# A Mamba-like mixer on one core: the decay of the state's output applied by VectorE in a bank of its own, the gate's product on GpSimd

## What was changed

The queries stay as they are. For c > 0 TensorE writes the state's product into bank 3, ahead of the product within the chunk, which alone goes to bank 0. VectorE multiplies bank 3 by `ecs` into a new tile `y` in SBUF, and adds bank 0 to it; for c = 0 it copies bank 0 to `y`. ScalarE squares `y` instead of the bank. The gate's product, which VectorE did as it read the bank, is now GpSimd's, from `y`, at the end of its step. `ecs` holds each head's row on that head's 64 partitions, so half the elements in a partition, loaded by two transfers, which wait for VectorE's product of the step before. On GpSimd `dtx2` moves ahead of `differences`, and `scaled` ahead of `causal` for c = 0.

```diff
--- before.py
+++ after.py
@@ -461,7 +461,8 @@
         L = [sb(f"L{i}", [128, 2, B, 128]) for i in range(2)]
         BT = [sb(f"BT{h}", [128, B, 128]) for h in range(2)]
         dtx, dtx2, S, Sdl = (sb(n, [128, B, 2, P]) for n in ("dtx", "dtx2", "S", "Sdl"))
-        ecs = sb("ecs", [128, 2, B, 128])
+        ecs = sb("ecs", [128, B, 128])
+        y = sb("y", [128, B, 128])
         rsB = sb("rsB", [128, B, 128])
         ms, r0, rn = (sb(n, [128, 128]) for n in ("ms", "r0", "rn"))
 
...
@@ -614,6 +616,8 @@
                     if h == 0:
                         wait(pe, s.S_done, p * (CH - 1) + c)
                     wait(pe, s.masked_done, 2 * g)
+                    if h:
+                        wait(pe, s.y_kept, g)
                     for b in range(B):
                         mm = pe.matmul(bank[2 + h][:, b * 128:(b + 1) * 128], buf[BB0 + 2 * h][:, b, q],
                                        buf[BC0 + 2 * h][:, b, q], start=True, stop=True)
@@ -624,7 +628,7 @@
 
                 if c == 0:
                     wait(pe, s.piece_final, p * NC + 10)
-                wait(pe, s.sq_done, g)
+                wait(pe, s.y_kept, g)
                 for b in range(B):
                     mm = pe.transpose(bank[0][:, b * 128:(b + 1) * 128], buf[BX][:, b, q], m.ident[:, :])
                 mm.then_inc(s.xT_ready, 1)
@@ -642,19 +646,19 @@
                     proj(NP // 2 * (p + 1), used, i, slot)
 
 
+
                 wait(pe, s.masked_done, 2 * g + 2)
                 wait(pe, s.dtx_done, g + 1)
                 if c > 0:
                     wait(pe, s.S_done, p * (CH - 1) + c)
-                    wait(pe, s.decayed, p * (CH - 1) + c)
+                    for b in range(B):
+                        for h in range(2):
+                            mm = pe.matmul(bank[3][h * P:(h + 1) * P, b * 128:(b + 1) * 128], S[:, b, h, :],
+                                           buf[BC0 + 2 * h][:, b, q], start=True, stop=True)
                 for b in range(B):
                     for h in range(2):
                         mm = pe.matmul(bank[0][h * P:(h + 1) * P, b * 128:(b + 1) * 128], dtx[:, b, h, :], L[c % 2][:, h, b, :],
-                                       start=True, stop=(c == 0))
-                    if c > 0:
-                        for h in range(2):
-                            mm = pe.matmul(bank[0][h * P:(h + 1) * P, b * 128:(b + 1) * 128], S[:, b, h, :],
-                                           buf[BC0 + 2 * h][:, b, q], start=False, stop=True)
+                                       start=True, stop=True)
                 mm.then_inc(s.y_ready, 1)
 
                 if c < CH - 1:
@@ -775,8 +779,8 @@
                             .then_inc(s.BT_done, 1)
                 for k in (1, 2):
                     if k == 2:
-                        wait(act, s.y_done, g + 1)
-                        act.activation(squares(c), both(bank[0]), ACT.Square).then_inc(s.sq_done, 1)
+                        wait(act, s.y_kept, g + 1)
+                        act.activation(squares(c), y[:, :, :], ACT.Square).then_inc(s.sq_done, 1)
                     if more:
                         n, i, slot, uses = args(k)
                         tap(1 - u, n, i, slot)
@@ -879,7 +883,16 @@
                 conv_of(0)
                 conv_of(1)
                 wait(dve, s.y_ready, g + 1)
-                dve.tensor_tensor(m.ynT[u][:, :, q], both(bank[0]), m.conv[u][BZ][:, :, q], ALU.mult).then_inc(s.y_done, 1)
+                wait(dve, s.sq_done, g)
+                wait(dve, s.y_gated, g)
+                if c > 0:
+                    k = p * (CH - 1) + c
+                    wait(dve, s.ecs_loaded, 32 * k)
+                    dve.tensor_tensor(y[:, :, :], both(bank[3]), ecs[:, :, :], ALU.mult).then_inc(s.y_decayed, 1)
+                    wait(dve, s.y_decayed, k)
+                    dve.tensor_tensor(y[:, :, :], both(bank[0]), y[:, :, :], ALU.add).then_inc(s.y_kept, 1)
+                else:
+                    dve.tensor_copy(y[:, :, :], both(bank[0])).then_inc(s.y_kept, 1)
                 if c < CH - 1:
                     wait(dve, s.sadd_ready, p * (CH - 1) + c + 1)
                     if c > 0:
@@ -969,42 +982,46 @@
 
 
                 wait(pool, s.rsB_loaded, 32 * g)
+                wait(pool, s.y_gated, g)
                 yn = m.ynT[u][:, :, c * 128:(c + 1) * 128]
                 pool.tensor_tensor(yn, yn, rsB[:, :, :], ALU.mult).then_inc(s.yn_done, 1)
 
-            def decay(p, u, c):
-
-
-                at = conv_tile[u][:, BC0:BC1 + 1:2, :, c * 128:(c + 1) * 128]
-                wait(pool, s.ecs_loaded, 16 * (p * (CH - 1) + c))
-                wait(pool, s.scores_ready, 2 * (p * CH + c) + 2)
-                pool.tensor_tensor(at, at, ecs[:, :, :, :], ALU.mult).then_inc(s.decayed, 1)
+            def gated(u, c, g):
+
+                wait(pool, s.y_kept, g + 1)
+                at = slice(c * 128, (c + 1) * 128)
+                pool.tensor_tensor(m.ynT[u][:, :, at], y[:, :, :], m.conv[u][BZ][:, :, at], ALU.mult).then_inc(s.y_gated, 1)
 
             def step(it, p, u, c, more):
                 g = p * CH + c
                 prev = not first(it, u, c)
                 if prev:
                     newton(g)
-                if c > 0:
-                    decay(p, u, c)
                 if c < CH - 1:
-                    differences(p, u, c + 1)
-                    wait(pool, s.diff_sub, g + 2)
+                    if c == 0:
+                        wait(pool, s.pair_tabs, p + 1)
                     wait(pool, s.dtx_done, g + 1)
                     pool.tensor_tensor(dtx2[:, :, :, :], dtx[:, :, :, :], spread(tab_of(u, 1, c)), ALU.mult)\
                         .then_inc(s.dtx2_done, 1)
-                    causal(c + 1)
+                    differences(p, u, c + 1)
+                    wait(pool, s.diff_sub, g + 2)
                     if c > 0:
                         wait(pool, s.S_done, p * (CH - 1) + c)
                         pool.tensor_tensor(Sdl[:, :, :, :], S[:, :, :, :], spread(tab_of(u, 2, c)), ALU.mult)\
                             .then_inc(s.sdl_done, 1)
+                    elif prev:
+                        scaled(g, 1 - u, CH - 1)
+                    causal(c + 1)
+                    if c > 0:
+                        scaled(g, u, c - 1)
                 elif more:
                     differences(p + 1, 1 - u, 0)
                     wait(pool, s.diff_sub, g + 2)
-                if prev:
-                    scaled(g, u if c else 1 - u, (c - 1) % CH)
+                if c == CH - 1:
+                    scaled(g, u, c - 1)
                 if c == CH - 1 and more:
                     causal(0)
+                gated(u, c, g)
 
             def trip(it, last=False):
                 for u in range(2):
@@ -1049,9 +1066,10 @@
 
             def load_ecs(p, c):
 
-                wait(sp, s.decayed, p * (CH - 1) + c - 1)
-                sp.dma_start(ecs[:, :, :, :], erows_dram[2 * p:2 * p + 2, :, c * 128:(c + 1) * 128].partition_broadcast(128))\
-                    .then_inc(s.ecs_loaded, 16)
+                wait(sp, s.y_decayed, p * (CH - 1) + c - 1)
+                for h in range(2):
+                    sp.dma_start(ecs[h * P:(h + 1) * P, :, :], erows_dram[2 * p + h, :, c * 128:(c + 1) * 128].partition_broadcast(P))\
+                        .then_inc(s.ecs_loaded, 16)
 
             def spread_roots(g):
```

More of the change, by code:

```diff
@@ L476, in mixer @@
                  "piece_final", "pair_tabs", "rows_stored", "cs_loaded0", "cs_loaded1", "diff_sub", "diff_ready", "exp_done", "scores_ready", "masked_done", "xT_ready",
-                 "dtx_done", "dtx2_done", "BT_ready", "BT_done", "ecs_loaded", "decayed", "y_ready",
+                 "dtx_done", "dtx2_done", "BT_ready", "BT_done", "ecs_loaded", "y_decayed", "y_ready",
+                 "y_kept", "y_gated",
                  "y_done", "sadd_ready", "sdl_done", "S_done", "sq_done", "ss_ready", "ms_done", "rn_log", "r0_done", "rn_chain", "rs_done",
```

## The computation

```python
def _L0_attn_ref(x, Win, Wout, A_log, dt_bias, conv_w_x, conv_w_b, conv_w_c):
    ...
    xc = jax.nn.silu(_causal_conv(x_ssm, conv_w_x))
    Bc = jax.nn.silu(_causal_conv(Bm, conv_w_b))
    Cc = jax.nn.silu(_causal_conv(Cm, conv_w_c))
    A = -jnp.exp(A_log)
    decay = jnp.exp(dt * A)
    dtx = dt[..., None] * xc

    def step(h, inp):
        dec_t, dtx_t, B_t, C_t = inp
        h = dec_t[..., None, None] * h + dtx_t[..., None] * B_t[:, :, None, :]
        y = jnp.einsum('bhpn,bhn->bhp', h, C_t)
        return (h, y)
    ...
    y = y * jax.lax.rsqrt(jnp.mean(y * y, axis=-1, keepdims=True) + 1e-06)
    y = y * jax.nn.silu(z)
    return y.reshape(B, T, H * P) @ Wout.T
```

## Baseline

| | |
|---|---|
| time, median of 3 runs | 2104.87 us (2098.14 to 2111.92) |
| profiled execution | 2107.98 us, span 2106.2 us |
| TensorE busy | 1841.4 us, 87% of the span |
| VectorE busy | 1370.7 us, 65% |
| ScalarE busy | 1062.6 us, 50% |
| GpSimd busy | 822.7 us, 39% |
| mean granted TensorE clock | 0.948 of full speed |

### One profiled run, no edit

How to read it: one execution, slowest core, us unless ns; L and a number is a source line. 1 busy time by engine, 2 the same in 40 slices (tenths; PEclk the granted TensorE clock), 3 DMA queues, 4 the chain that set the end, 5 groups by cost and what they waited for, 6 DMA issues and landing times. The chain is left out here.

```text
span 2106.2 us, 32957 instructions
## 1 busy us (share of the span) xinstructions
PE 1841.4 (87%) x11624; PEld 1480.9 (70%) x11624; DVE 1370.7 (65%) x2041; ACT 1062.6 (50%) x1800; POOL 822.7 (39%) x818
## 2 busy tenths in 40 slices
PE   6888998998998998998989987478897989898997
PEld 5666777777777777777777766366675667676765
DVE  4657777877877777687777762377764555545553
ACT  2446656666656666566566562111104644545462
POOL 3015445545444545444455355110002443434341
PEclk9889999999999999999999997679997999999999
DMA  4102222233232233232222222500001000000000
GB/s 126 44 16 63 79 84 74 76 85 81 63 86 82 66 80 84 66 85 71 82 73 80 65 76 61 191 0 1 0 0 37 1 1 12 1 10 0 11 1 11
DMA packets 175482, 111.85 MB, mean 53 GB/s; under 512 B 8720, under 2 KB 172208, under 8 KB 175024
## 3 DMA queue, kind: packets, MB, share of 16 engines
q1 hardware_dynamic: 175344, 109.91, 18.8%
HBM read 107.00 MB, written 2.88 MB: 52 GB/s over the span
## 5 line engine op out<-in xcount | busy, mean ns | idle before, releaser
L828 DVE SCALAR_TENSOR_TENSOR conv<-piece,w,conv 128x1022 f32<-128x1022 f32 (+2 forms) x480 | 612.3, 1278 | 161.1 <-ACT conv L726 149.6
L77 PE MATMUL piece<-xnT_hi,w_hi 128*128 128x512 f32 x768 | 326.5, 425 | 9.8 <-DVE conv L828 8.5
L79 PE MATMUL piece<-xnT_hi,w_lo 128*128 128x512 f32 x768 | 308.1, 401 | 0.0
L78 PE MATMUL piece<-xnT_lo,w_hi 128*128 128x512 f32 x768 | 307.8, 401 | 0.0
L1899 DVE TENSOR_REDUCE at_nm<-at_S 128x1 f32<-128x128 f32 (+3 forms) x256 | 119.5, 486 | 190.5 <-PE at_S L1691 189.9
L959 POOL TENSOR_TENSOR rn<-r 128x128 f32<-128x128 f32 x64 | 25.7, 402 | 517.1 <-ACT r L746 517.1
L726 ACT ACTIVATE conv<-piece,w 128x1024 f32<-128x1024 f32 x160 | 177.6, 1110 | 93.4 <-PE piece L79 93.4
L737 ACT ACTIVATE conv<-conv 128x1024 f32<-128x1024 f32 x160 | 169.3, 1058 | 98.2 <-DVE conv L828 97.5
L1819 ACT ACTIVATE at_P<-at_S,at_nm 128x128 f32<-128x128 f32 (+3 forms) x256 | 136.1, 532 | 160.0 <-DVE at_nm L1899 159.1
L77 PEld LDWEIGHTS piece<-xnT_hi,w_hi 128*128 128x128 f32 x768 | 150.1, 195 | 44.0 <-DVE conv L828 14.2
L79 PEld LDWEIGHTS piece<-xnT_hi,w_lo 128*128 128x128 f32 x768 | 148.7, 194 | 34.3
(11 more groups left out here) (266 smaller groups left out, 4065.6 us busy)
## 6 DMA issues: line engine op xcount, KB each, us to landing
L<-cs_rows SPq DMA_DIRECT2D x64, 512.0 KB, 5.1
ecs<-ecs_rows SPq DMA_DIRECT2D x48, 512.0 KB, 5.5
rsB<-rs_rows SPq DMA_DIRECT2D x128, 128.0 KB, 3.1
w<-in_w_pack SPq DMA_DIRECT2D x16, 778.0 KB, 4.9
conv<-in_x SPq DMA_DIRECT2D x8, 512.0 KB, 5.5
conv<-in_d_w SPq DMA_DIRECT2D x2, 1024.0 KB
wo<-in_w_out SPq DMA_DIRECT2D x8, 256.0 KB, 2.8
mi_ew<-in_expert_w SPq DMA_DIRECT2D x1, 2048.0 KB
```

Source lines behind the costliest of these rows:

```text
L77: pe.matmul(out, w[0], x[0], start=first, stop=False)
L78: pe.matmul(out, w[0], x[1], start=False, stop=False)
L79: return pe.matmul(out, w[1], x[0], start=False, stop=last)
L828: dve.scalar_tensor_tensor(dst, piece[slot][:, :, 0:T - k], tap_w(u, ch, TAPS - 1 - k), dst, ALU.mult, ALU.add)\
```

## A guess before measuring

TensorE was taken to set the mixer's pace, busy 551 of 600 us. Of at most 69 us freed from waits for GpSimd, half was to survive VectorE's added work: 35 us, so 2070 us, range 2044 to 2096 us.

## Timing with the edit

The changed kernel takes 2123.43 us (median of 4 runs, 2119.61 to 2129.54), the kernel before 2101.51 us (median of 4, 2086.61 to 2111.92). The two profiled executions lie closer together than the medians, with spans of 2106.2 and 2117.7 us.

What follows compares the result with a forecast made beforehand.

Steps and rivals of the forecast that it cites:

- TensorE sets the pace, so what counts is its idle time: Mixer: TensorE busy 551 of 600 us, VectorE 447, GpSimd 291; what counts is how much of TensorE's 49 idle us goes.
- Both waits for GpSimd should nearly vanish: TensorE's waits in the mixer stretch, y products for the decay (21.9 us) and state's addition for dtx2 (12.8 us), nearly vanish.
- At most 69 us come free, and half survives: Over the mixer's 64 steps, removed GpSimd waits free at most 2 x 34.7 = 69 us; an estimated half, 35 us, survives.
- Added work on VectorE hurts only where VectorE is last, and in the steps with an output product TensorE has work enough to cover it: VectorE's second operation on y delays the squares, 33 us of work; TensorE covers it in output-product steps, not the other half.
- The way to the other side: VectorE's chain limits nearly all steps, eats the freed 69 us, adds about 20 us net: 2125 us; slower by over 1%: 0.06.

## Review

### Why the prediction was wrong

**The main cause.** The forecast was 2070 us, with 2044 to 2096 as its range; the kernel took 2123.4. The change makes VectorE do one operation of 0.68 us more in 48 of 64 steps, 33 us of work, and most of what is added to VectorE's step lengthens the step; the waits for GpSimd that the change removed were worth about 4 us. The changed kernel with one operation in place of two (the state's part of y left out, the start of VectorE's loop where the whole change has it) took 0.9993 of the time before (0.9973 to 1.0013); with both operations the ratio is 1.0122 (1.0093 to 1.015). The difference, 0.0129 of 2100 us, is 27 us for the second operation, four fifths of its price. The two ratios come from different sessions, each beside the kernel before; from their intervals I estimate 20 to 34 us.

**"TensorE sets the pace, so what counts is its idle time": this step failed.** It was read from busy times, 551 of 600 us for TensorE against 447 for VectorE. The 551 us are no error: TensorE was idle 48.7 us. But idle time taken away in one place came back in another: TensorE was idle 53.2 us of the 600 with the whole change, and 45.5 with GpSimd's decay left out of the kernel before and nothing else changed. And VectorE's 153 idle us could not take in the added work. Half of them lie in a ring: TensorE computes a piece into one of two buffers, ScalarE applies the first tap, VectorE the other three (3.9 us in one run), and only then is the buffer free for TensorE. VectorE's largest wait before was for that first tap, and ahead of the tap ScalarE waited for the piece's last matmul:

```profile
DVE conv L828 <- ACT conv L726: 74.9, 49, 2.4
ACT conv L726 <- PE piece L79: 36.6, 27, 3.5
```

(waits of the kernel before in the stretch 400 to 1000 us: total us, times, longest). So two engines can each look partly idle while the ring as a whole has little room. That the ring is what takes the gain back is argued from the code and these waits. The Trainium skill, "Perfetto Trace Analysis", section "Identifying the Most-Contended Engine", warns that matmul busy time is a poor measure of TensorE's headroom and that the share of weight loads is one of the better ones. This trace agrees in part. By weight loads TensorE was busy 456 of 600 us before, 76%, next to VectorE's 447 us, 75%: by that measure TensorE did not stand out as the one engine that sets the pace. But the 76% do not mean a spare quarter: the loads of a piece take 0.19 us and start 0.23 us apart, so with its matmuls back to back (648.1 to 650.6 us of the kernel before) TensorE's weight loads were busy 2.05 of 2.5 us, 82%.

**"Both waits for GpSimd should nearly vanish": right.** The y products' wait went from 21.9 to 0.0 us and the state addition's from 12.8 to 0.0, in a stretch of 600 us.

**"At most 69 us come free, and half survives": the mis-sized term.** With GpSimd's decay left out of the kernel before, and nothing added anywhere, the same two waits were also 0.0, and the kernel took 0.9977 of its time (0.9952 to 1.0001): about 4 us, not 69 and not 35. The idle time moved to where TensorE waits for VectorE, ahead of a piece, from 5.0 to 23.3 us in the stretch, and to the mean square, which waits for the squares of VectorE's y, from 7.2 to 17.1. I saw this coming for one kind of step, where y is read behind a convolution that began late, but took the wait to be local to that step and halved the gain by estimate. Over a trip of eight steps nearly all of the gain was taken back: without the decay the trip fell by 0.6 us of 148.7, where a trip's share of the 69 us is nearly 9; one step fell by 1.3 us and the next two rose by 0.3 and 0.5.

**"Added work on VectorE hurts only where VectorE is last, and in the steps with an output product TensorE has work enough to cover it": this failed too.** The four steps of a trip with an output product grew from 79.6 to 80.8 us together, no less than the other four, from 69.1 to 70.1. Two of them lost most of all: chunks 2 and 3 of the second pair grew from 19.69 to 20.86 us and from 18.57 to 20.09 us, while chunk 1 fell from 22.36 to 21.03. The delay was looked for on the path from y to the squares. An idle operation of 0.68 us in 48 steps, added to the kernel before, gave a ratio of 1.0121 (1.0084 to 1.0158) ahead of y, and 1.0117 (1.0079 to 1.0155) at the end of VectorE's step, off that path. Where it stands makes no difference that was measured. In both kernels part of this was VectorE's code fetching at the start of its loop; with the loop moved to another place in the program the operation ahead of y gave 1.0095 (1.0066 to 1.0124), 20 of its 33 us. That it delays the next convolutions and with them the buffers is the likely path, not a measured one: in that kernel TensorE's wait ahead of a piece grew only from 5.0 to 6.3 us in the stretch, and at the mean square from 7.2 to 10.9.

**The way to the other side.** It was named in the prediction, with 2125 us: VectorE's chain as the limit in nearly all steps eats the freed time and adds to it. The direction is what happened, at 2123.4 us. That its sum came so near is partly luck: it took 33 us of added work in part of the steps for about 20 us, where the second operation cost 27 and 4 us of the freed time remained, and four steps of eight got longer, not nearly all. It was given 6 chances in 100 and left out of the range because the price of a removed gap was taken from the gap's own rows.

**What stays open.** GpSimd's part, less work and a new order, is worth nothing measurable by itself: the changed kernel with one operation stands at 0.9993, the kernel before without the decay at 0.9977, with intervals that overlap. The ring was not tested: no run gave the pieces a third buffer, and none took work away from VectorE in the kernel before. ScalarE's order may have a part in it too: its squares, which waited 82.2 us of the stretch before for VectorE's y, stand ahead of the first tap of the step's last piece. It was not tried whether the gate's product on GpSimd alone, which would take nothing from VectorE when y still has to be read from its bank, has any price. GpSimd and VectorE did not slow each other more than before: a VectorE convolution operation takes 1278 ns in both kernels and its read of the bank 684 ns before, 682 and 691 ns after. TensorE's clock is no part of the difference either: the granted clock was 0.99 in the stretch in both, and below 0.8 in 18 of its 600 slices of 1 us before and in 16 after.

### What to carry to other kernels

Before pricing a gap at its length, ask what the engine would meet next without it: here 69 us of removed waits were worth 4 us, since the same engine then waited for buffers and results of another engine. An engine that is busy 75% of the time may still have no room for more, as when its idle time is a wait inside a ring that it closes itself; here moving work onto it from an engine with more idle time cost most of the work's price (27 of 33 us), and an idle operation 20 of 33. The test is cheap: add one idle operation to that engine, or leave out the gap's cause, and time it.

### What the runs showed of the hardware that was not expected

Where VectorE's loop lies in its program costs time. Three kernels had VectorE stand idle at the start of a trip of the loop, with no releaser in the profile: the changed one with one operation in place of two, and the kernel before with an idle operation, ahead of y or at the end of the step. They have 6 to 14 instructions more in a trip of VectorE's loop than the kernel before. The one with the idle operation ahead of y (timeline of VectorE):

```profile
748.65 1.28 DVE L847 TENSOR_TENSOR acc<-acc,piece 128x512 f32<-128x512 f32 x2 [5.36 <-PE piece L586]
755.40 0.29 DVE L855 TENSOR_SCALAR ms<-scan 128x128 f32<-128x128 f32 x1 [5.46 <-issue]
```

VectorE's loop has 258 instructions in the kernel before, starting at its instruction 309, and 39 packets of about 8 KB came over queue 14 in the whole run. With 272 instructions from 322 on (one operation in place of two) it was 69 packets, with the same 272 from 328 on 44; with 270 from 322 on (idle operation ahead of y) 69, with the same 270 from 328 on 44; with 264 from 316 on (idle operation at the end) 64; with 278 from 328 on, the whole change, 44. The move by six instructions took the ratio from 1.0026 (1.0007 to 1.0045) to 0.9993 (0.9973 to 1.0013), and for the kernel with the idle operation ahead of y from 1.0121 to 1.0095. In both cases the two intervals overlap; the packets and the idle time are the firmer evidence. The Trainium skill, "Runtime: NRT & Kernel Launch", section "Instruction fetch mechanics", says that each engine's instruction memory is a FIFO refilled in blocks of 16 KB, and that a taken branch to a block outside the current window forces a fetch before execution goes on. The idle time at the loop's start agrees with the second: it is gone, with 25 packets, when only the loop's place is moved. On the size the measurement differs: the packets of queue 14, 0.57 MB in 69, were of 8 KB. So a comparison of two kernels with a loop can be off by some 0.3% for no reason in their work, and the count of instruction packets in the profile tells when.

A gap on TensorE can also cost more than its length. In the step of the kernel before with 2.35 us of idle time ahead of the y products, the granted clock was 0.50 in the slice from 657 to 658 us, the 1.2 GHz level, and 0.57 from 656.5 to 659.8; the y products took 3.3 us, where in a step at the full clock (from 619.1 us) they took 2.0. It did not follow each time: the stretch has four gaps of 2.35 to 2.39 us there, and behind two of them the granted clock stayed at 1.00.
